# Attention, layer norms and a routed feed-forward on one core: the eight bias corrections moved into units 1 and 2

### What is the reference?

```python
# x: (2, 1024, 128), 16 heads of 8, bias_table: (255, 16)
q, k, v = heads(x @ Wq.T), heads(x @ Wk.T), heads(x @ Wv.T)
attn = softmax(einsum('bhsd,bhtd->bhst', q, k) * 128 ** -0.5)
rel_idx = arange(S)[:, None] - arange(S)[None, :] + (S - 1)   # clipped to the table by the gather
attn = attn + bias_table[rel_idx].transpose(2, 0, 1)          # after the softmax
a = layernorm(einsum('bhst,bhtd->bhsd', attn, v)) * gamma + beta
x = layernorm(x + a)
# feed-forward: top 2 of 8 experts by x @ Wr.T, the picks sorted by expert and cut
# into 8 equal chunks; chunk e goes through gelu(chunk @ W1[e]) @ W2[e]
x = layernorm(x + weighted_sum_of_both_picks)
```

### What does the change do?

Units 1 and 2 make four corrections each, behind chunks 3, 4, 6 and 7, in place of three in unit 1, three in unit 2 (behind chunks 3, 5 and 7) and two in unit 4 (behind chunks 3 and 5). VectorE's copies in unit 4, which stood between the second norm and the reading of the unit, are gone with them. In GpSimd's program the wait for the eight corrections and the fill of toep stand ahead of the first wait for a variance, where they stood behind the second inverse root.

```diff
-CORRECTIONS = {1: [(0, 0), (0, 1), (0, 2)], 2: [(0, 3), (1, 0), (1, 1)], 4: [(1, 2), (1, 3)]}
+CORRECTIONS = {1: [(0, 0), (0, 1), (0, 2), (0, 3)], 2: [(1, 0), (1, 1), (1, 2), (1, 3)]}
+CORRECTION_CHUNKS = [3, 4, 6, 7]
...
             for it, (_, first, nt) in enumerate(ITS):
+                if it == 0:
+                    pool.wait_ge(corr_ready, B * NG)
+                    nc.gpsimd.memset(toep[:].rearrange("p h c -> p (h c)"), ONES_PAIR).then_inc(k_filled, 1)
                 for k in range(2):
                     pool.wait_ge(var_ready, it * 2 + k + 1)
                     settle(pool)
                     inverse_roots(nt)
-                if it == 0:
-                    pool.wait_ge(corr_ready, B * NG)
-                    nc.gpsimd.memset(toep[:].rearrange("p h c -> p (h c)"), ONES_PAIR).then_inc(k_filled, 1)
                 pool.wait_ge(x1_ready, it + 1)
...
-                if u in CORRECTIONS and c % 2 == 1 and 0 <= c // 2 - 1 < len(CORRECTIONS[u]):
-                    correction(*CORRECTIONS[u][c // 2 - 1], 1 - u % 2)
+                if u in CORRECTIONS and c in CORRECTION_CHUNKS:
+                    correction(*CORRECTIONS[u][CORRECTION_CHUNKS.index(c)], 1 - u % 2)
...
                         second_norm(it)
-                        if u in CORRECTIONS:
-                            copy_corrections(CORRECTIONS[u], 1 - u % 2)
                         read_unit(u)
```

### What did one profiled run look like?

One profiled execution on the slowest core, in us unless ns is written; L12 is line 12 of the kernel. 1 busy time (PEld: TensorE's weight loads), 2 busy tenths in 40 slices (PEclk: granted clock), 3 DMA queues, 4 the chain that ended last, 5 costly groups with the idle time before them and its releaser, 6 DMA issues.

```text
span 376.0 us, 6792 instructions
## 1 busy us (share of the span) xinstructions
PE 339.7 (90%) x2749; PEld 133.6 (36%) x2749; DVE 130.4 (35%) x493; ACT 271.8 (72%) x327; POOL 111.6 (30%) x146
## 2 busy tenths in 40 slices
PE   7779999998899999999999999998678999999590
PEld 4322222222131222122222353343334677786240
DVE  4855123426245212613110742442641112222042
ACT  2589999999699999999999999997121342222014
POOL 9100350002400340200160205304155076647522
PEclk9999999999899999999999999999559999999986
DMA  4767539900170013300010001000004243331253
GB/s 139 203 189 193 127 143 377 387 31 3 48 190 20 23 38 85 119 0 3 7 51 2 2 2 37 23 3 30 1 30 114 76 155 123 127 114 43 60 205 112
DMA packets 21630, 34.15 MB, mean 91 GB/s; under 512 B 2686, under 2 KB 15485, under 8 KB 21469
## 3 DMA queue, kind: packets, MB, share of 16 engines
q1 hardware_dynamic: 15980, 16.64, 15.1%
q0 software_dynamic: 5184, 16.34, 12.8%
q10 hardware_dynamic: 432, 0.72, 0.6%
HBM read 13.12 MB, written 14.27 MB: 73 GB/s over the span
## 4 chain that ended last, share of the span: by engine, by line
PE 44%; ACT 38%; DVE 7%; DMA 3%; issue 3%; POOL 3%; DVEq 0%; ACTq 0%; POOLq 0%
ACT probs L655 37%; PE bank L746 13%; PE s L949 7%; PE s L954 7%; PE s L735 7%; DVE stats L1180 1%; PE bank L778 1%; DVE qk_max L1049 1%; PE s L694 1%; PE bank L694 1%; PE bank L764 1%; DMA xt_sb<-in_x_t 1%; PE bank L807 1%; POOL by_rank L548 1%; PE bank L940 1%
## 5 line engine op out<-in xcount | busy, mean ns | idle before, releaser
L655 ACT ACTIVATE probs<-s 128x1024 f32<-128x1024 f32 x256 | 236.3, 1167 | 7.6 <-PE s L735 5.8
L746 PE MATMUL bank<-probs,v_aug 128*16 128x512 f32 (+1 forms) x1280 | 136.0, 515 | 1.3 <-DVE v_aug L1073 0.8
L548 POOL DMA_INDIRECT by_rank<-pay,row_idx x32 | 31.2, 976 | 82.6 <-DVE pay L1272 74.3
L678 ACT ACTIVATE probs<-s 128x512 f32<-128x512 f32 x32 | 19.1, 597 | 45.3 <-PE s L949 45.3
L735 PE MATMUL s<-q_all,toep 64*128 64x256 bf16 (+1 forms) x384 | 46.2, 311 | 3.1 <-ACT probs L655 0.2
L735 PE MATMUL s<-q_all,k_all 64*128 64x512 bf16 x256 | 41.1, 386 | 2.1 <-ACT probs L655 1.3
L746 PEld LDWEIGHTS bank<-probs,v_aug 128*16 128x16 f32 x1280 | 24.4, 95 | 47.4 <-issue 39.9
L579 POOL DMA_INDIRECT by_slot<-xt_sb,meta_to x32 | 30.8, 963 | 23.5 <-DVE xt_sb L1384 13.6
L526 POOL TENSOR_TENSOR rstd<-var_eps,expo 128x4 f32<-128x4 f32 (+1 forms) x10 | 9.0, 899 | 85.8 <-DVE var_eps L1186 85.8
L735 PEld LDWEIGHTS s<-q_all,toep 64*128 64x128 bf16 x384 | 13.3, 94 | 49.8 <-ACT probs L655 40.3
L954 PE MATMUL s<-w_g,probs 128*128 128x128 f32 x256 | 29.8, 275 | 0.8 <-ACT probs L678 0.8
(11 more groups left out here) (193 smaller groups left out, 275.1 us busy)
## 6 DMA issues: line engine op xcount, KB each, us to landing
by_rank<-xg POOLq DMA_DIRECT2D x1, 8580.0 KB, 27.5
w_g<-in_w SPq DMA_DIRECT2D x16, 256.0 KB, 2.8
q_all<-part SPq DMA_DIRECT2D x24, 128.0 KB, 5.3
toep<-in_bias_toeplitz SPq DMA_DIRECT2D x1, 2048.0 KB, 10.5
v_aug<-by_slot SPq DMA_DIRECT2D x4, 512.0 KB, 5.3
k_all<-part SPq DMA_DIRECT2D x12, 128.0 KB, 2.4
toep<-part SPq DMA_DIRECT2D x12, 128.0 KB, 2.4
xb<-in_x_rows POOLq DMA_DIRECT2D x1, 1024.0 KB, 7.1
```

The costliest lines, as they stand in the source:

```text
L548: pool.indirect_dma_start(out=by_rank, in_=pay[k][:, t, :], in_offset=None, out_offset=bass.IndirectOffsetOnAxis(ap=row_idx[:, k, t:t + 1] ...
L655: nc.scalar.activation(probs[:, at:at + GROUP, :], GROUPS[g % BUFS], ACT.Exp, scale=SCALE).then_inc(probs_ready, 1)
L678: nc.scalar.activation(h_t[c % 2][:, f, :], SLOTS[f], ACT.Gelu).then_inc(gelu_done, 1)
L746: last = nc.tensor.matmul(bank[OW * hh:OW * hh + VW, u % 2, 0:nt * P], v_aug[:, b * KC + c, h * VW:(h + 1) * VW], probs[:, at, i * nt * P: ...
```

### How long did it take before?

| | |
|---|---|
| median of 3 runs | 379.32 us (379.27 to 379.36) |
| the profiled execution's own time | 377.77 us |
| its span in the trace | 376.0 us |
| TensorE busy | 339.7 us (90%) |
| ScalarE busy | 271.8 us (72%) |
| VectorE busy | 130.4 us (35%) |
| GpSimd busy | 111.6 us (30%) |
| share of the chain that ended last | TensorE 44%, ScalarE 38%, VectorE 7% |

### What was predicted before the run?

The prediction took ScalarE's exponentials to set the pace, starved in unit 4 by TensorE's wait for VectorE's copy. Removed idle of 3.98 us less 1.2 us for moved corrections gave -2.8 us: 376.5 us, range 375.6 to 377.7.

### Did it help?

Change in run time: -1.1%.

| | before | after |
|---|---|---|
| median | 379.24 us (377.64 to 379.36, 6 runs) | 375.82 us (372.34 to 375.94, 6 runs) |
| ratio after to before | | 0.9894, 95% interval 0.9861 to 0.9927 |
| the profiled execution | 377.77 us | 375.78 us |
| its span | 376.0 us | 374.0 us |

The kernel became faster: 3.42 us by the medians, 1.06% by the ratio, which puts it at 379.24 x 0.9894 = 375.2 us. The ratio is that of the means, 374.94 to 378.95: four of the six executions of the kernel after took 375.78 to 375.94 us, the other two 373.86 and 372.34.

What follows compares the result with a forecast made beforehand.

Steps and rivals of the forecast that it cites:

- What bounds the stretch, and which wait ends last: Attention units: ScalarE's exponentials set the pace, 0.926 us each; in unit 4 TensorE's 3.21 us wait for VectorE's copy starves ScalarE.
- The size of the removed wait: Unit 4: ScalarE's three idle times all go, 3.23 + 0.48 + 0.27 = 3.98 us, all on the path.
- The cost of the moved work: Units 1 and 2: one more correction each at 0.65 us, 1.2 of 1.3 us charged as ScalarE idle in units 1 to 3.
- the closer spacing of the corrections: Units 1 and 2: copies between chunks 3 and 4 and between 6 and 7 have 1.5 us of room, cost nothing.
- The fill of the key operand off the path: GpSimd's program: the earlier fill of the key operand and the loads behind it are off the path.
- The strongest way to the slower side: Unit 4 or 5: norm chain stalls TensorE at another wait as long, 1.3 us simply added, 380.6 us; slower given 0.03.
- The sum and its range: Whole kernel: -3.98 + 1.2 = -2.8 us, giving 376.5 us, range 375.6 to 377.7.

### Why was the prediction right in kind and too small in size?

The main cause of the gain is that TensorE's wait in unit 4 is gone. There the last of eight bias corrections had to wait for VectorE to copy the one before it out of a PSUM bank, and that copy stood in VectorE's program behind two layer norms. The measure is a stretch of 93 of ScalarE's exponentials, from unit 0 to the first weighting of the router. With only VectorE's two copies moved ahead, one behind the centering and one behind the first norm, and both corrections left in unit 4, it took 85.89 us in one trace, against 90.34 (90.50 in a second trace of the kernel before): removing the wait is worth 4.45 us. With the change it took 87.19 and 87.20 us in two executions, 3.15 less than before.

- **What bounds the stretch, and which wait ends last: right.** The prediction said that ScalarE sets the pace and that TensorE's wait for VectorE's copy starves it. ScalarE's idle times of 3.23, 0.48 and 0.27 us behind that wait are gone after the change, and none took their place in units 4 and 5.
- **The size of the removed wait: this step failed.** The prediction put it at 3.98 us, the sum of the three idle times as the profile lists them. It measured 4.45. Such an entry runs from the end of one exponential to the start of the next. Where nothing waits, though, the next one starts before the one ahead has ended, so a wait also takes away that overlap. The rows show it; each is one exponential, first the kernel before:

```profile
92.25 1.13 ACT L655 ACTIVATE probs<-s 128x1024 f32<-128x1024 f32 x1
96.61 1.02 ACT L655 ACTIVATE probs<-s 128x1024 f32<-128x1024 f32 x1 [3.23 <-PE s L735]
97.53 1.02 ACT L655 ACTIVATE probs<-s 128x1024 f32<-128x1024 f32 x1
99.03 1.02 ACT L655 ACTIVATE probs<-s 128x1024 f32<-128x1024 f32 x1 [0.48 <-PE s L735]
99.95 1.02 ACT L655 ACTIVATE probs<-s 128x1024 f32<-128x1024 f32 x1
101.24 1.02 ACT L655 ACTIVATE probs<-s 128x1024 f32<-128x1024 f32 x1 [0.27 <-PE s L735]
```

The same six with the copies moved:

```profile
91.15 1.13 ACT L655 ACTIVATE probs<-s 128x1024 f32<-128x1024 f32 x1
92.11 1.09 ACT L655 ACTIVATE probs<-s 128x1024 f32<-128x1024 f32 x1
93.03 1.08 ACT L655 ACTIVATE probs<-s 128x1024 f32<-128x1024 f32 x1
93.93 1.10 ACT L655 ACTIVATE probs<-s 128x1024 f32<-128x1024 f32 x1
94.84 1.11 ACT L655 ACTIVATE probs<-s 128x1024 f32<-128x1024 f32 x1
95.74 1.12 ACT L655 ACTIVATE probs<-s 128x1024 f32<-128x1024 f32 x1
```

From start to start, the three waits make intervals of 4.36, 1.50 and 1.29 us where the kernel without them has 0.96, 0.90 and 0.90. That is 3.40 + 0.60 + 0.39 = 4.39 us lost in place of 3.98, and it leaves 0.06 of the 4.45 for the rest of the stretch. The kernel before lists one more idle time, 0.18 us in unit 5, that the kernel with the copies moved does not list. It was no gain: from start to start that interval is 1.30 us in both (111.22 to 112.52, and 105.68 to 106.98).

- **The cost of the moved work: right in its price of 0.65 us each, a little low in the sum.** The prediction charged 1.2 us of 2 x 0.65 = 1.3. The stretch is 85.89 us with no correction moved, 86.54 with one moved into units 1 and 2 and 87.19 with two: 0.65 us for each, 1.30 in all. TensorE had no slack there, so all of it reached ScalarE. Only 0.69 us of it shows as listed idle time, three times 0.23. As predicted, the closer spacing of the corrections cost nothing in itself: TensorE waited for no copy of a correction.
- **The fill of the key operand off the path: right.** With the corrections moved but GpSimd filling as late as before, the stretch stayed at 87.19 us.
- **The strongest way to the slower side**, the norm chain stalling TensorE at another wait in unit 4 or 5: it did not happen with the change. It did happen in one execution with seven corrections in units 1 and 2 and the eighth left in unit 4 (a wait of 1.87 us at the start of unit 5). That kernel filled the key operand late, beside the second norm; with the fill moved behind that norm the wait was gone.
- **The sum and its range: too small a gain, and too narrow.** With the measured terms the sum is -4.45 + 1.30 = -3.15 us, against -2.8 predicted, and would have given 376.1 us, still inside the range of 375.6 to 377.7. The median of 375.82 lies inside it too, but the ratio over all executions puts the kernel at 375.2, below it. So the second thing that the prediction missed is a term that it put at nothing, what executions differ by outside the stretch. Two executions of the kernel after had spans of 374.0 and 370.8 us with the same stretch: 2.72 us of that lay ahead of it, where the first eight projections took 5.54 us in one and 3.67 in the other and unit 0 ran for a while at half clock in the first only. Behind the stretch the eight traces took 254.28 us where the granted clock was 0.96 on the mean, 256.28 where it was 0.94, and 254.74 to 255.62 in the six with 0.95. What decides this in a single execution is not shown. How the ratio's 4.0 us divide between the change and what single executions add stays open; the interval, 0.9861 to 0.9927, holds both 4.0 and 3.15.

The change also bought less than was to be had in the stretch. Moving only VectorE's copies makes it 1.30 us shorter than moving the corrections, since it takes away the same wait without putting more work where TensorE is full. By whole execution times the two could not be told apart (ratios of 0.9919 and 0.9894 to the kernel before, with intervals that overlap).

### What carries over to other kernels?

Where an engine waits for another's small operation, look first at what stands ahead of that operation in the other engine's program: here, moving two copies of 0.42 us up in the queue took away 4.45 us, while moving the work that waited for them gave 3.15. Price a removed wait from start to start of the operations on the engine that sets the pace, and not by the idle time listed between them: that time leaves out the overlap that the wait takes away. Charge in full the work that is moved into a stretch where the engine has no slack. When executions of a kernel differ by more than the change is worth, compare the time from one marked instruction to another, and widen the range by what lies outside the two.

### What did the hardware show beyond that?

GpSimd's fill of 128x4096 words (3.52 us) and VectorE's normalising operations, from SBUF to SBUF, did not run side by side. With the fill begun 0.09 us ahead, the four operations took 4.08 us in place of 1.12, in three kernels. The view by source line shows that a single one of them took nearly all of it (columns: count, shortest, median and longest in ns); the kernel with the eighth correction left in unit 4:

```profile
L1191 DVE TENSOR_SCALAR pay<-y_ln,mv,rstd x14: 328/344/3503, 94.5 to 247.0; 128x128 f32<-128x128 f32 x14
```

The Trainium skill, in "SBUF — State Buffer", section "Who interferes with whom", says that the two engines share one pair of SBUF ports as an exclusive lock, that a tensor_scalar can take it in a 2-port mode, and that the later of the two is blocked for the whole instruction of the first. The trace agrees: 3503 ns for one operation with a median of 344, and no slowing of the other three. VectorE's copy out of PSUM was not held: beside the earlier fill of the kernel after (69.78 to 73.29) the copy of 128x512 at 70.09 took 0.68 us, as it does elsewhere.

Both long waits of TensorE in these traces cost more than their length. The one of 3.21 us in unit 4 cost 4.45 us of the stretch; the one of 1.87 us at the start of unit 5, with the eighth correction left in unit 4, cost 89.62 - 86.54 = 3.08 us. In both the granted clock fell from 2.4 to 1.2 GHz for a while behind the wait: in the kernel before it was 0.66 on the mean from 96 to 101 us, against 1.00 from 101 to 119, and the first eight products behind the wait took 1.73 us, against 1.05:

```profile
96.72 1.73 PE L746 MATMUL bank<-probs,v_aug 128*16 128x512 f32 x8
```

In the other it was 0.66 from 99 to 104 us. In a second trace of the kernel before, the wait of 3.21 us was followed at once by a correction of 1.34 us in place of 0.84. In unit 0 such a slow stretch came in one execution of the kernel after (1.91 us for eight products) and not in the other (1.05), with the same 0.8 us of idle ahead of it; the other had its slow stretch earlier, between 12 and 19 us. What decides where it falls is not shown.
